# Graph and expert layers on one core: order of VectorE's four steps in the gated edge pass, and added TensorE products in a router block

**Trace summary.** One profiled execution on the slowest core, in us unless ns is written; L12 is line 12 of the kernel. 1 busy time (PEld: TensorE's weight loads), 2 busy tenths in 40 slices (PEclk: granted clock), 3 DMA queues, 4 the chain that ended last, 5 costly groups with the idle time before them and its releaser, 6 DMA issues. The chain is left out here.

```text
span 5366.1 us, 78003 instructions
## 1 busy us (share of the span) xinstructions
PE 3846.8 (72%) x19055; PEld 2850.8 (53%) x19056; DVE 2230.6 (42%) x6089; ACT 1261.7 (24%) x3515; POOL 1938.8 (36%) x2021
## 2 busy tenths in 40 slices
PE   3777776237345554476799999969688888888697
PEld 2555554114244443465465656545366766666586
DVE  6455556500444443423100000052466666666723
ACT  2455554101000000122000000011244443343322
POOL 2455554471466666355100000012244433333043
PEclk7788887558666777688899999965799999999698
DMA  6565552000033332165444454434344433333266
GB/s 197 155 167 149 152 151 64 18 1 0 12 98 90 92 90 60 38 189 179 135 140 137 139 147 136 136 92 112 129 115 114 114 113 99 106 106 106 72 201 207
DMA packets 423883, 611.27 MB, mean 114 GB/s; under 512 B 149273, under 2 KB 287651, under 8 KB 423491
## 3 DMA queue, kind: packets, MB, share of 16 engines
q1 hardware_dynamic: 310578, 327.46, 21.1%
q0 software_dynamic: 104112, 273.76, 17.9%
q10 hardware_dynamic: 9056, 8.43, 0.5%
HBM read 517.83 MB, written 91.59 MB: 114 GB/s over the span
## 5 line engine op out<-in xcount | busy, mean ns | idle before, releaser
L882 POOL DMA_INDIRECT eg_rows<-t_edge,src_i x416 | 394.8, 949 | 758.9 <-DVE eg_pre L1728 618.0
L2240 POOL DMA_INDIRECT stage<-t_row,f_take x168 | 162.4, 967 | 1275.3 <-POOLq L2087 1158.4
L1138 PE MATMUL ps<-sum_hot,sum_rows 128*128 128x128 f32 x1664 | 314.2, 357 | 392.9 <-issue 176.4
L1402 PE MATMUL ps<-cv_cells,xn 128*128 128x384 f32 (+2 forms) x1600 | 536.4, 493 | 65.7 <-DMA cv_cells<-t_cells 65.7
L285 POOL DMA_INDIRECT t_cells<-times_seen,cell x416 | 413.5, 994 | 417.0 <-PEq L325 153.8
L882 POOL DMA_INDIRECT ag_rows<-t_att,src_i x416 | 396.3, 953 | 390.0 <-DVE ag_msg L1006 261.8
L1138 PEld LDWEIGHTS ps<-sum_hot,sum_rows 128*128 128x128 f32 x1664 | 280.9, 254 | 426.5 <-issue 303.4
L882 POOL DMA_INDIRECT sum_rows<-t_row,src_i x416 | 396.8, 954 | 218.2 <-issue 114.8
L1402 PEld LDWEIGHTS ps<-cv_cells,xn 128*128 128x128 f32 x1600 | 304.5, 191 | 278.4 <-DMA cv_cells<-t_cells 66.1
L1680 PE MATMUL ps<-eg_w,eg_rT 128*128 128x256 f32 x1664 | 450.3, 395 | 1.1 <-issue 0.6
L1080 PE MATMUL ps<-featT,ag_msg 128*128 128x128 f32 x1664 | 351.8, 343 | 107.8 <-DVE ag_msg L1006 101.8
(11 more groups left out here) (414 smaller groups left out, 6334.5 us busy)
## 6 DMA issues: line engine op xcount, KB each, us to landing
cv_cells<-t_cells SPq DMA_DIRECT2D x225, 384.0 KB
cv_cells<-t_cells SPq DMA_DIRECT2D x75, 448.0 KB
xn<-in_L_ffn_W SPq DMA_DIRECT2D x57, 512.0 KB
t_cells<-zeros SPq DMA_DIRECT2D x17, 1664.0 KB
xn<-in_L_ffn_expert_w SPq DMA_DIRECT2D x110, 256.0 KB
ag_trow<-t_dst SPq DMA_DIRECT2D x104, 256.0 KB
t_cells<-zeros POOLq DMA_DIRECT2D x8, 1664.0 KB
eg_eaT<-in_edge_attr SPq DMA_DIRECT2D x208, 64.0 KB
```

The costliest lines, as they stand in the source:

```text
L882: nc.gpsimd.indirect_dma_start(out=rows[:, j, :], out_offset=None, in_=table, in_offset=bass.IndirectOffsetOnAxis(ap=src_i[:, n:n + 1], ax ...
L1138: mm = nc.tensor.matmul(ps[:, j % BANKS, k * EC:(k + 1) * EC], lhs, hot[:, j, :], start=True, stop=True)
L1402: mm = nc.tensor.matmul(ps[:, bank(q, k, half), 0:at.stop - at.start], source(l)[:, s, k * 128:(k + 1) * 128], cells[:, n % CR, at], start ...
L2240: nc.gpsimd.indirect_dma_start(out=xd[:, j, :], out_offset=None, in_=t_row, in_offset=bass.IndirectOffsetOnAxis(ap=take_row[:, n:n + 1], a ...
```

**Starting point.**

| | before |
|---|---|
| time, median of 3 | 5379.5 us |
| profiled execution: its time / its span | 5368.4 us / 5366.1 us |
| TensorE matmul busy | 3846.8 us (72%) |
| TensorE weight load busy | 2850.8 us (53%) |
| VectorE busy | 2230.6 us (42%) |
| ScalarE busy | 1261.7 us (24%) |
| GpSimd busy | 1938.8 us (36%) |
| mean granted TensorE clock | 0.828 of full speed |
| gated edge pass | about 3868 to 4992 us of the span |
| router block of the third expert layer | about 3507 to 3545 us of the span |

**Computes.**

```python
def _L3_gnn_ref(x, edge_index, edge_attr, W1, b1, W2, b2, Wg, bg, gamma, beta):
    src, dst = (edge_index[0], edge_index[1])
    ei = jnp.concatenate([x[src], edge_attr], axis=-1)
    core = jnp.maximum(ei @ W1 + b1, 0.0) @ W2 + b2
    gate = jax.nn.sigmoid(ei @ Wg + bg)
    msg = gate * core
    agg = jax.ops.segment_sum(msg, dst, num_segments=x.shape[0])
    out = agg + x
    ...                     # layer norm

def _L2_ffn_ref(x, router_w, router_b, W1, b1, W2, b2):
    xf = x.reshape(-1, D)                       # x is normalized by its caller
    logits = xf @ router_w.T + router_b         # 32 experts
    idx = jnp.argmax(logits, axis=-1)
    ...                     # one expert for each row
```

**Change tried.** In the gated pass the part `message` becomes two, `biased` and `gated`, and the table's `add` of chunk n stands between them. In the router block TensorE gets seven products of 512 columns ahead of the wait for the router's weights, and one of 128 columns after each tile's logits but the last; they write PSUM bank 7, which nobody reads.

```diff
-                    def message(n, i, j, first):
-                        s = j
+                    def biased(n, i, j, first):
                         dve.wait_ge(g.core_ready.sem, g.core_ready.at(n + 1))
                         if not first:
                             dve.wait_ge(g.agg_ready.sem, g.agg_ready.at(n - GE + 1))
-                        nc.vector.tensor_tensor(msg[:, s, :], ps[:, j, 0:D], b2[:], ALU.add).then_inc(g.msg_done.sem, 1)
+                        nc.vector.tensor_tensor(msg[:, j, :], ps[:, j, 0:D], b2[:], ALU.add).then_inc(g.msg_done.sem, 1)
+
+                    def gated(n, i, j, first):
+                        s = j
                         dve.wait_ge(g.msg_done.sem, g.msg_done.at(2 * n + 1))
                         dve.wait_ge(g.gate_done.sem, g.gate_done.at(n + 1))
                         nc.vector.tensor_tensor(msg[:, s, :], msg[:, s, :], pre[:, s, D:2 * D], ALU.mult).then_inc(g.msg_done.sem, 1)
...
-                    steps(dve, NCH, GE, [(3, gpre), (1, message), (0, add)])
+                    steps(dve, NCH, GE, [(3, gpre), (1, biased), (0, add), (1, gated)])
...
-        ZB, LB = 0, 4
+        ZB, LB, UB = 0, 4, 7
...
             @block.tensor
             def _(pe):
+                def unread(columns):
+                    nc.tensor.matmul(ps[:, UB, 0:columns], ident[:], xres[:, 0:2, :].rearrange("p t d -> p (t d)")[:, 0:columns], start=True, stop=True)
+                for _n in range(7):
+                    unread(512)
                 pe.wait_ge(g.loaded.sem, g.loaded.at(32))
...
                     turn_row(pe, t, ZB)
                     if t >= 1:
                         logits(t - 1)
+                        unread(128)
                 logits(NT - 1).then_inc(g.y_ready.sem, 1)
```

**Predicted.** The gated pass was taken as paced by VectorE in part of every four chunks and by TensorE in the rest. 5379.5 - 25 (gated pass) - 9 (router block) = 5345 us, between 5312 and 5385.

**Effect.** The kernel now needs 0.54% more time.

| | before | after |
|---|---|---|
| time, median of 10 | 5380.0 us | 5408.25 us |
| ratio to before | | 1.0054 (95% interval 1.0044 to 1.0064) |
| span of the profiled execution | 5366.1 us | 5404.1 us |
| gated pass, first bias addition to last | 1122.0 us | 1158.1 us |
| router block, first logits product to last | 28.5 us | 21.5 us |

The change made the kernel slower by 28.3 us. The two parts it touches account for that: in the two profiled executions the gated pass takes 36.1 us more and the router block 7.0 us less, 29.1 us together. The two spans are 38.0 us apart, because in these two single executions the stages ahead of the router block, which the change leaves alone, also differ, by 6.8 us, and the others by about 2.

What follows compares the result with a forecast made beforehand.

Steps and rivals of the forecast that it cites:

- A VectorE round shrinks from 1.81 to 1.61 us where the dependent pair is parted: Gated pass: with the table addition between bias and gate's product, a VectorE round shrinks by about 0.20 us, to 1.61.
- The price of the pair: Gated pass: bias addition and dependent gate's product cost 0.54 us from start to start, an independent pair 0.34.
- the two in four of the forecast: Gated pass: two rounds of every four paced by VectorE, TensorE following to about 1.65 us; 33 us gained at most.
- Where TensorE leads, the table addition's wait for the one-hot product only eats the gap; 25 us gained: Gated pass: where TensorE leads, the table addition waits for the one-hot product, eating the gap; 25 us booked.
- The router block ends 9 us sooner if the seven products hold the clock (0.65): Router block: products in TensorE's idle time hold full clock, chance 0.65; ends some 9 us sooner, 2 us on average.
- The 12 us that they were to cost with the clock not held: Router block: if the clock isn't held, the seven products and the 24 small ones cost about 12 us.
- The strongest way to the other side, 5413 us: Gated pass: one-hot product 0.2 us late in two of four chunks, 42 us less 20; router clock lost, 12; slower: 0.13.

**Why the prediction was wrong.**

The forecast was 5345 us, between 5312 and 5385, faster. Measured were 5408.25 us against 5380.0, slower by 0.54%.

The main cause: in VectorE's new order (bias addition, table addition, gate's product) the gate's product stands behind the table addition, and the table addition waits for TensorE's one-hot product of the chunk before. In the rounds behind the attribute products the gate's product came 1.89 us after the bias instead of 0.54, and TensorE, which needs it for its next one-hot product, paused for 2.02 us in one piece. The gated pass went from 1122.0 to 1158.1 us. About 23 us of that are plain waiting, by the groups of four chunks in which the clock stayed full (10.30 and 11.01 us in median where they were 9.89 and 10.82, in the first half of the pass). About 13 us are the clock, which fell to half 33 times instead of 19.

Point by point:

- **A VectorE round shrinks from 1.81 to 1.61 us where the dependent pair is parted.** The price of the pair was right. With a table addition that has nothing to wait for between them (the addition taken from an older chunk), rounds took 1.60 us. With the change itself the two rounds that had taken 1.81 and 2.24 us took 1.74 and 2.09, since even there the addition started 0.47 and 0.58 us after the bias, not 0.34. And the rounds of 1.81 us were fewer than the two in four of the forecast: in median one of four took that, the others 2.24, 2.49 and 4.69.
- **Where TensorE leads, the table addition's wait for the one-hot product only eats the gap; 25 us gained.** This is the step that failed: instead of 25 us gained, the pass lost 36, 23 of them by waiting and 13 by the clock. The gap is 0.13 us; the wait was 1.12 us in the group shown. The trace before showed it: there the table addition started 1.56 us after the bias and 0.59 us of idle time stood ahead of it, though the gate's product filled part of the wait. The record of the one-hot product had ended over 2 us before the addition in both traces; its signal came late (at 4411.41 us for a record that ended at 4409.33), and why stays open. An instruction that waits may stand in front of nothing that another engine needs. Put ahead of both bias and product, the same addition cost 166 us; taken from an older chunk (with freer attribute products, which gave nothing by themselves), it cost nothing: that kernel took 8 us less than before and 21 less than the new order alone.
- **The clock in the gated pass.** The forecast left it out. Two pauses of about 1 us became one of 2, and the falls rose from 19 to 33. Filled with three unread products per four chunks, the new order had no fall and took 5387.5 us, where the same order, with only the attribute products' waits loosened, took 5422.7 and the kernel before 5386.9. The Trainium skill, "TensorE: Matmul & The Clock Gate", section "HAM oscillation — how this bites in real kernels", tells of bursts of products with waits for DMA between them, of 3 to 5 us, after each of which the next burst starts at the low clock. The traces here agree as to the pattern, with 3.4 us at half clock per fall; the waits here are for VectorE, and shorter ones, of 2.0 to 2.3 us in the trace after, already stood ahead of the falls.
- **The router block ends 9 us sooner if the seven products hold the clock (0.65).** Right in mechanism, a little large in size. The clock was 1.00 where it had been 0.50, and the block's logits took 21.5 instead of 28.5 us; alone, the added products brought the kernel 5.7 us (ratio 0.9987, 0.9975 to 0.9998). The 12 us that they were to cost with the clock not held were not put to the test; with it held, the seven took 6.25 us of time in which TensorE had been idle.
- **The strongest way to the other side, 5413 us.** It named the right wait, and its time is 5 us from the measured one, partly by luck: it took the product to be 0.2 us late in two chunks of four, where it was 1.35 us late in one, 0.27 to 0.47 in the other three, and the clock added to it; and it took the router's clock as lost, which was held.

How much of the order's loss is seen depends on the clock of before. On a slower chip, where the old order had 37 falls and 50 long pauses already, the new order alone (36 falls) cost 12.6 us (ratio 1.0016, 1.0005 to 1.0027) instead of 36, and the two traced passes there were equally long (1180.4 and 1178.9 us).

**What to carry to other kernels.**

Before filling the gap between two dependent instructions, ask what the filler itself waits for, and who waits for the second of the pair. A filler whose operand comes from the engine that needs the result closes a loop between the two engines. Compare also how the other engine's pauses are cut: on TensorE one pause of 2 us was worse than two of 1, and three unread products in it, once per four chunks, were worth 35 us (5422.7 to 5387.5).

**What the runs showed of the hardware.**

Every fall of TensorE's clock in the gated pass lasted 3.4 us, but for three of 6.8 us in the kernel with the table addition ahead of both bias and product. A fall cost about 1 us of time (31.6 us for 32 of them), not the 1.7 us that half speed would cost a TensorE that is always busy. The falls followed pauses of about 2 us, in one piece (2.03 us ahead of the fall at 4107) or in two close ones (1.30 and 1.00 us ahead of the fall at 4417 in the trace before).

The end of a TensorE record is not the moment at which others may go on: behind the attribute products the signal of a one-hot product rose 2.1 us after its record's end, where in the next round it rose at most 0.1 us after it (record to 4413.15, signal at 4413.16).

The same kernel before took 5380.0, 5386.9 and 5453.8 us in three sessions, the last two of them on two different chips. In the slowest, the old pass showed 37 falls instead of 19.
